# Attention product of a graph transformer: high and low parts of v in one stationary tile

### What is the reference?

```python
q2 = (q @ wiq.T + biq).reshape(N, H, D).transpose(1, 0, 2)     # N = 384, H = 16, D = 64
k2 = (k @ wik.T + bik).reshape(N, H, D).transpose(1, 0, 2)
v2 = (v @ wiv.T + biv).reshape(N, H, D).transpose(1, 0, 2)
scores = jnp.einsum('hnd,hmd->hnm', q2, k2) * scale + mask[None]
attn = jax.nn.softmax(scores, axis=-1)
out = jnp.einsum('hnm,hmd->hnd', attn, v2)
out = out.transpose(1, 0, 2).reshape(N, OUT_F)
return out @ wo.T + bo
```

### What was edited?

The high and low parts of v2 of one head now lie side by side, 64 + 64 columns, as one stationary tile. A head takes six matmuls: for each of three node tiles the high and the low part of the probabilities stream against it. Rows of one half of the result hold the products with the high part of v, rows of the other half those with its low part. ScalarE copies one half to `o_part`, VectorE adds the other half to it in `o_sum`, and the split of `o_sum` into the parts of `oT` is a step of its own (`attend_split`), behind the evacuation of the next head's probabilities. Two output units change places, and the load of one row moves to a later place.

```diff
     for h in range(H0):
         steps.append(("probs", h))
+        if h:
+            steps.append(("attend_split", h - 1))
         if h + 1 < H0:
             steps.append(("exps", h + 1))
             steps.append(("normalise", h + 1))
@@
         steps.append(("attend", h))
+        if h == H0 - 1:
+            steps.append(("attend_split", h))
     steps.append(("ffn_mean", 1))
-    run("wo", 5, 7)
+    unit("wo", 6)
+    unit("wo", 5)
@@ buffers
-        v2 = at("v2", [P, 2, NT, D], F32R, R2)
+        v2 = at("v2", [P, NT, 2 * D], F32R, R2).rearrange("p t (h a d) -> p t h a d", a=2, d=DH)
+        o_sum = at("o_sum", [P, N], F32, ROWS_AT)
+        o_part = at("o_part", [P, N], F32, ROWS_AT + 1.5)
@@ SyncE
-                        load_row("wg0", lambda: wait_emptied(sp, "v2.1.2"))
+                    if (name, i) == ("g1", 1):
+                        load_row("wg0", lambda: sp.wait_ge(o_split, H0))
@@ ScalarE
-                                hi_part(v2[:, 0, t, sl], v2f[:, t, sl])
+                                hi_part(v2[:, t, c * KD:(c + 1) * KD, 0], v2f[:, t, sl].rearrange("p (h d) -> p h d", d=DH))
@@
                 if kind == "attend":
                     h = s[1]
+                    hs, other = slice(64 * (h % 2), 64 * (h % 2) + 64), slice(64 - 64 * (h % 2), 128 - 64 * (h % 2))
+                    wait_full(act, f"attend.{h}")
+                    act.activation(o_part[hs], out_of(f"attend.{h}")[other, 0:N], ACT.Copy).then_inc(o_copied, 1)
+                if kind == "attend_split":
+                    h = s[1]
                     hs = slice(64 * (h % 2), 64 * (h % 2) + 64)
                     if h == 0:
                         wait_unit(act, "k1", 7)
-                    hi_part(TT["o"][hs, 0, h // 2], out_of(f"attend.{h}")[hs, 0:N], f"attend.{h}")
+                    wait_emptied(act, f"attend.{h}")
+                    hi_part(TT["o"][hs, 0, h // 2], o_sum[hs])
@@ VectorE
                 if kind == "attend":
...
-                    lo_part(TT["o"][hs, 1, h // 2], out_of(f"attend.{h}")[hs, 0:N], TT["o"][hs, 0, h // 2], f"attend.{h}")
+                    if h == 0:
+                        wait_emptied(dve, "v2.1.2")
+                    dve.wait_ge(o_copied, h + 1)
+                    emptied(dve.tensor_tensor(o_sum[hs], out_of(f"attend.{h}")[hs, 0:N], o_part[hs], ALU.add), f"attend.{h}")
+                if kind == "attend_split":
+                    h = s[1]
+                    hs = slice(64 * (h % 2), 64 * (h % 2) + 64)
+                    wait_emptied(dve, f"attend.{h}")
+                    lo_part(TT["o"][hs, 1, h // 2], o_sum[hs], TT["o"][hs, 0, h // 2]).then_inc(o_split, 1)
@@ TensorE
                                 if c == 0 and kk >= 2:
-                                    wait_emptied(pe, f"attend.{4 * kk - 5}")
+                                    pe.wait_ge(o_split, 4 * kk - 4)
@@
-                    js = slice(h // 2 * P, (h // 2 + 1) * P)
-                    full(products(out_of(pr)[:, 0:N], [(lambda p, m=m: v2[:, p, m, js], lambda p, m=m: probT[:, p, m])
-                                                       for m in range(NT)]), pr)
+                    for m in range(NT):
+                        for p in (HI, LO):
+                            last = pe.matmul(out_of(pr)[:, 0:N], v2[:, m, h].rearrange("p a d -> p (a d)"), probT[:, p, m], start=(m == 0 and p == HI),
+                                             stop=(m == NT - 1 and p == LO))
+                    full(last, pr)
```

More of the change, by code:

```diff
@@ L560, in gps_kernel @@
         ln_stats, ln_rstd, nat_ready = sem("ln_stats"), sem("ln_rstd"), sem("nat_ready")
+        o_copied, o_split = sem("o_copied"), sem("o_split")
         counted, dis_ready = sem("counted"), sem("dis_ready")
@@ L1414, in _ @@
                                 if name == "v2":
-                                    low, high, src = v2[:, 1, t, sl], v2[:, 0, t, sl], v2f[:, t, sl]
+                                    hd = slice(c * KD, (c + 1) * KD)
+                                    low, high, src = v2[:, t, hd, 1], v2[:, t, hd, 0], v2f[:, t, sl].rearrange("p (h d) -> p h d", d=DH)
                                 else:
```

### What does the profiler show before the change?

How to read it: one execution, slowest core, us unless ns; L and a number is a source line. 1 busy time by engine, 2 the same in 40 slices (tenths; PEclk the granted TensorE clock), 3 DMA queues, 4 the chain that set the end, 5 groups by cost and what they waited for, 6 DMA issues and landing times. The chain is left out here.

```text
span 851.1 us, 11617 instructions
## 1 busy us (share of the span) xinstructions
PE 794.9 (93%) x4313; PEld 697.0 (82%) x4315; DVE 597.0 (70%) x1221; ACT 385.0 (45%) x804; POOL 97.0 (11%) x105
## 2 busy tenths in 40 slices
PE   5899999899999899998996799999998989999998
PEld 4788878789999899986883588788877769999886
DVE  8988879846545788876698777797776575575331
ACT  4222222354434666664577436664474122555220
POOL 3000009500000000001102212101010230000000
PEclk9999999999999999999999899999999999999999
DMA  5521223332344232169844358233223325244340
GB/s 181 171 72 53 75 100 99 123 124 89 111 136 131 74 106 83 55 211 299 242 136 98 92 161 218 80 124 124 67 83 99 87 91 139 76 148 138 134 136 37
DMA packets 28775, 102.17 MB, mean 120 GB/s; under 512 B 3736, under 2 KB 3864, under 8 KB 28464
## 3 DMA queue, kind: packets, MB, share of 16 engines
q1 hardware_dynamic: 24784, 86.76, 30.1%
q0 software_dynamic: 3936, 14.68, 8.1%
HBM read 91.99 MB, written 1.57 MB: 110 GB/s over the span
## 5 line engine op out<-in xcount | busy, mean ns | idle before, releaser
L1149 DVE TENSOR_TENSOR w_lo<-raw,w_hi 128x1024 fp32r<-128x1024 f32 x140 | 183.5, 1319 | 73.9 <-ACT w_hi L871 73.4
L871 ACT ACTIVATE w_hi<-raw 128x1024 fp32r<-128x1024 f32 x140 | 147.2, 1055 | 123.5 <-PE bank L1879 80.5
L1831 PE MATMUL bank<-xn1T,w_hi 128*128 128x384 f32 x448 | 115.2, 337 | 0.0
L1879 PE MATMUL bank<-w_hi,xn3T 128*128 128x512 f32 x288 | 94.9, 402 | 0.0
L1831 PEld LDWEIGHTS bank<-xn1T,w_hi 128*128 128x128 f32 x448 | 80.0, 188 | 0.9
L1831 PE MATMUL bank<-xn1T,w_lo 128*128 128x384 f32 x224 | 75.0, 335 | 0.0
L1831 PE MATMUL bank<-xn4T,w_hi 128*128 128x384 f32 x256 | 65.2, 335 | 2.2 <-DVE xn4T L1140 2.2
L1879 PEld LDWEIGHTS bank<-w_hi,xn3T 128*128 128x128 f32 x288 | 55.6, 193 | 11.6
L1879 PE MATMUL bank<-w_lo,xn3T 128*128 128x512 f32 x144 | 57.2, 397 | 0.0
L1831 PEld LDWEIGHTS bank<-xn4T,w_hi 128*128 128x128 f32 x256 | 46.1, 188 | 2.4 <-issue 2.4
L1831 PE MATMUL bank<-xn4T,w_lo 128*128 128x384 f32 x128 | 42.8, 334 | 0.0
(11 more groups left out here) (349 smaller groups left out, 1767.4 us busy)
## 6 DMA issues: line engine op xcount, KB each, us to landing
raw<-weights SPq DMA_DIRECT2D x140, 512.0 KB, 3.3
row_sb<-rows SPq DMA_DIRECT2D x6, 512.0 KB, 5.4
kcat<-kcat POOLq DMA_DIRECT2D x16, 192.0 KB, 3.0
base<-rows POOLq DMA_DIRECT2D x6, 512.0 KB, 10.8
w2r<-w_in SPq DMA_DIRECT2D x1, 2048.0 KB, 8.1
w1r<-w_in POOLq DMA_DIRECT2D x1, 2048.0 KB, 8.9
x_sb<-x_in SPq DMA_DIRECT2D x3, 512.0 KB, 4.7
row_sb<-rows SPq DMA_DIRECT2D x6, 256.0 KB, 4.7
```

The costliest lines, as they stand in the source:

```text
L871: act.activation(w_hi[:, u % RING], raw[:, u % RAW], ACT.Copy).then_inc(hi_split, 1)
L1149: dve.tensor_tensor(w_lo[:, u % RING], raw[:, u % RAW], f(w_hi[:, u % RING]), ALU.subtract).then_inc(unit_split, 1)
L1831: last = pe.matmul(out_of(pr)[:, 0:N], w[pa][:, slot, k * P:(k + 1) * P], TT[src][:, pb, k], start=(k == 0 and m == 0), stop=(k == KD - 1 ...
L1879: last = pe.matmul(out_of(pr)[:], tile[:, pa, k, ts], w[pb][:, at_, j * HALF:(j + 1) * HALF], start=(kk == 0 and j == 0 and m == 0 and nam ...
```

### How long did it take before?

| | before |
|---|---|
| median of 3 runs | 854.24 us (851.84 to 858.12) |
| the profiled execution | 852.8 us |
| its span, first to last instruction | 851.1 us |
| TensorE matmul busy | 794.9 us, 93% |
| VectorE busy | 597.0 us, 70% |
| ScalarE busy | 385.0 us, 45% |
| mean granted TensorE clock | 0.986 |

### Did it help?

The kernel now needs 0.91% more time.

| | before | after |
|---|---|---|
| median | 854.24 us, 11 runs (851.84 to 858.12) | 862.3 us, 11 runs (859.3 to 866.13) |
| ratio to before | | 1.0091, 95% interval 1.0069 to 1.0113 |
| the profiled execution | 852.8 us | 862.71 us |
| its span | 851.1 us | 860.6 us |
| TensorE matmul busy | 794.9 us | 791.4 us |

The change makes the kernel slower by about 8 us. Part of this goes with the mean granted clock of a run. So at equal clock the difference is about 4 to 7 us. Six of the eleven runs of the changed kernel had a clock of 0.978 or 0.980 and two of the 38; whether the new waits bring that about is not shown.

What follows compares the result with a forecast made beforehand. It took TensorE to set today's pace and a VectorE-ScalarE chain of 17.04 us a pair to set the new one in pairs with projection units: 854.2 + 3.1 - 2.1 = 855.2 us, range 847 to 863.

Steps and rivals of the forecast that it cites:

- the saving: Attention matmuls on TensorE: three of nine removed per head, 0.52 us a head, 1.05 us a pair, 8.4 us over 16 heads.
- a longer chain over VectorE and ScalarE: Pairs with projection units: this chain would need 17.04 us a pair, above today's 16.53 and TensorE's new 15.48.
- the other way that it had priced at 865 us: All 16 heads: late chain stalls TensorE about 0.6 us each, clock dips, saving lost; slower by over 1% got 0.19.
- TensorE sets the pace: Attention stage: TensorE busy nearly throughout a pair of heads of 16.53 us, nine attention matmuls starting every 0.174 us.
- The exponentials begin 0.98 us later in each head, 1.96 us a pair: Next head's exponentials wait for VectorE's add and ScalarE's split, starting at 309.5 instead of 308.56; reciprocal moves with them.
- VectorE has slack for 1.45 us of it, its wait for kcat: Each pair: VectorE's wait for kcat, 5.8 / 4 = 1.45 us, was taken to absorb that much of the 1.96 us delay.
- In the last four heads TensorE keeps its saving of 2.1 us: Last four heads, where VectorE has no q or k to evacuate: 4 x 0.52 = 2.1 us less.
- 3.1 us more in the heads with projection units: Six pairs with projection units, each 0.51 us longer: 3.1 us added in all.

Runs made afterwards that it cites:

- the 38: 38 runs of the kernel before, unchanged, taken with the follow-up experiments: 859.2 and 859.3 us at a clock of 0.980, 854.5 to 856.5 at 0.984, 851.7 to 853.8 at 0.986.

### Why was the prediction right in direction and short in size?

The forecast was 855.2 us in a range of 847 to 863; the kernel takes 862.3 us. It said that the saving would be lost to a longer chain over VectorE and ScalarE, and that is the main cause. It forecast 1 us more, and 8 us were measured. That 862.3 us still lies in the range is owed to its width: the course of things, with 0.56 us more in each projection head, a drop of the clock and nothing kept of the saving, was nearer to the other way that it had priced at 865 us.

**The main cause.** The change takes three matmuls of 0.174 us from each head and gives VectorE and ScalarE a longer evacuation: ScalarE's exponentials of the next head wait for VectorE's add and ScalarE's split of the sum, and VectorE has one more instruction. In the heads with projection units the matmuls were on no path that sets the time: with the six matmuls alone, and the evacuation of before, a pair of heads took 16.53 us as with nine, and the kernel 850.87 us beside 853.29. The longer evacuation was on that path: in the change the reciprocal comes 1.09 us later in the odd head, and the pair takes 17.65 us. Adding three matmuls to every head of the changed kernel left it at 17.62 us. Moving the split of the sum behind the exponentials took back 0.42 of the 1.12 us a pair; 0.70 us stayed, as VectorE's part of the split then stood in the chain.

**"TensorE sets the pace."** This step failed. In the kernel before a loop over three engines set it. TensorE's matmuls were busy 9.8 of 10 us in the stage, but matmuls overlap, so that share hides short waits; its 0.19 us wait for a bank of scores in each pair was the mark of a loop: VectorE empties the banks, TensorE computes the scores and the k2 unit (6.96 to 6.98 us to kcat, in the kernel before, in the changed one and with the six matmuls alone), VectorE and ScalarE go round to the banks again. The Trainium skill says in Perfetto Trace Analysis, Identifying the Most-Contended Engine, that the busy share of matmuls is no good measure of how near one is to the roofline, as they are pipelined; this trace agrees that they are, with rows of 0.33 us that start every 0.174 us. Under Optimization Strategy of the same page the Trainium skill says that a gap which repeats on the engine that should be saturated can mean too little SBUF or PSUM for the next tile; the wait of 0.19 us before and 1.80 us after, in each pair for a bank of scores, is such a gap, but no run here had more banks. TensorE's own work is 15.83 us a pair, measured in the kernel before once its k2 unit went ahead of the scores and its waits were gone.

**"The exponentials begin 0.98 us later in each head, 1.96 us a pair."** This held in sum, though its own terms (308.97 + 0.05 + 0.48 less 308.56) give 0.94 us a head, and ScalarE's split took 0.53 us and not 0.48: the reciprocal comes 0.85 us later in the even head and 1.09 us in the odd one, 1.94 us together. Moving the split behind the exponentials brought the way from kcat to the reciprocal back from 6.22 to 5.13 us, the value of before.

**"VectorE has slack for 1.45 us of it, its wait for kcat."** This is the term of the pairs that was mis-sized, since the wait was not free. VectorE had waited 1.44 us in each pair for ScalarE's kcat. Of these 0.60 us stayed, so only 0.84 us were slack: 1.94 - 0.84 = 1.10 us, and the pair grew by 1.12 where 0.51 was forecast. The wait ends when the k2 unit is done, and that unit starts only when VectorE has freed the banks of scores. A late VectorE moves the end of its own wait. The 0.85 us by which the exponentials and the reciprocal came later in the even head passed beside TensorE's 6.98 us and cost nothing; the 1.09 us of the odd head were paid in full. With the k2 unit ahead of the scores the whole wait became slack and the pair took 16.96 us, close to the sum of the prediction (16.53 - 1.45 + 1.96 = 17.04).

**"In the last four heads TensorE keeps its saving of 2.1 us."** This failed: they took 0.77 us more. The last three heads gave back 0.52 us in all, and head 12 took 16.13 us instead of 14.84. There ScalarE waited 4.3 us instead of 3.0 for the load of a weight unit, VectorE behind it 3.9 instead of 2.5, and TensorE's scores 2.6 instead of 0.5 for the bank that VectorE empties; no run took this wait away alone. With the six matmuls and the evacuation of before, the last three heads gave back 1.5 us and head 12 took 0.70 us more, so even there 0.8 us of the 2.1 were kept.

**The sum by stages.** The forecast had 3.1 us more in the heads with projection units and 2.1 us less in the last four. In the profiled executions the first ten steps from head to head add 4.80 us and the eleventh, head 11, 1.63; the last four heads add 0.77; 1.83 us arise ahead of head 0 and 0.47 us behind head 15, 9.5 us in all. Without the clock in head 11, the pairs missed by 1.8 us and the last four heads by 2.9.

**What the clock adds.** A drop of the granted clock in head 11 of the profiled execution cost about 1.6 us (10.95 us for the step of that head, where the odd heads ahead took 9.38), and about 2 us arose ahead of the change's first instruction, where the clock was 0.89 instead of 1.00 from 24 to 40 us. The spans differ by 9.5 us, the medians by 8, and runs of equal mean clock by about 4 to 7.

### What carries over to other kernels?

A wait is slack only if what ends it does not depend on the engine that waits; follow the releaser back until it leaves the loop, over a shared bank in particular, before counting it. A short wait that repeats in every round on an engine that looks full can mean that a loop sets the pace. Work of that engine which lies outside the loop (here the attention matmuls) is then free, added or removed, as long as all its work stays below the loop (15.83 us against 16.53 here). When a result gets a second evacuation step, put it where as little as possible on the loop waits for it: with the exponentials ahead of the split of the sum a pair took 17.23 us instead of 17.65. Look also for the step that closes the loop: with the k2 unit ahead of the scores a pair took 16.96 us, and 15.83 us in the kernel before.

### What did the runs show of the hardware?

ScalarE's copy of 64x384 from one half of the partitions of a bank to the other half in SBUF took 0.48 to 0.49 us, as long as the high part within one half before. Reading the sum from SBUF did not make the split cheaper than reading the bank had been: 0.52 to 0.53 us instead of 0.48 on ScalarE, 0.54 to 0.56 us on VectorE as before.

The granted clock of TensorE was 0.55 on average from 382.8 to 386.4 us of the changed kernel, and 1.00 right behind. Of the two levels of 1.2 and 2.4 GHz most of the stretch had the lower one: its matmuls of 384 columns started every 0.32 us, those behind it every 0.174 us. Ahead of it TensorE had waited 1.80 us for a bank and computed six scores. The same wait in the earlier pairs of that run was followed by no drop, so the length of that wait alone does not tell whether one follows.
